# GpSimd's row gathers written out as straight code, their index columns read in place

### Which function is being tuned?

```python
x = x + xattn(layernorm(x), ctx)                 # x (2, 1024, 512), ctx (2, 2048, 384)
h = layernorm(x)
def fff(h, node_w, node_b, w1, b1, w2, b2):      # one tree: 15 nodes, 16 leaves
    cur = 0
    for _ in range(4):
        cur = 2 * cur + 1 + (h . node_w[cur] + node_b[cur] >= 0)
    leaf = cur - 15
    return relu(h @ w1[leaf] + b1[leaf]) @ w2[leaf] + b2[leaf]
q, k, v = fff(h, ...q), fff(h, ...k), fff(h, ...v)
x = x + softmax(q k^T / sqrt(512)) v
```

### What was edited?

Every `x_slot` gather of all three passes, and the key and value gathers inside the third, is an instruction of its own, without a loop. Each reads its index column in `slot_index` or `token_slot` directly. The copy, the wait for it, the four small buffers and the semaphore `index_ready` are gone. The waits for free buffers have the same meaning as before, with constants for register values; the order of the gathers is the same. Query gathers and the second batch's keys and values keep copy and loop.

```diff
-        row_index = [sb(f"row_index{i}", [P, 1], I32) for i in range(4)]
...
-            def gather_keys(t, t0=0):
-
-                n = t + t0
-                if isinstance(n, int) and n == 0:
+            def gather_keys(t):
+                if t == 0:
                     for q in range(4):
                         pool.wait_ge(y_stored[q], stored_in(2, q))
-                at_least(pool, sk_turned, n)
-                rows_of(0, kv_index[0], k_rows, kv_index_ready, n, n * 2 + 1, k_in)
-                at_least(pool, v_ready, n)
-                rows_of(1, kv_index[1], v_rows, kv_index_ready, n, n * 2 + 2, v_in)
+                at_least(pool, sk_turned, t)
+                g.indirect_dma_start(out=k_rows[:, :], out_offset=None, in_=slot_rows[0],
+                                     in_offset=bass.IndirectOffsetOnAxis(ap=token_slot[:, t:t + 1], axis=0)
+                                     ).then_inc(k_in, 16)
+                at_least(pool, v_ready, t)
+                g.indirect_dma_start(out=v_rows[:, :], out_offset=None, in_=slot_rows[1],
+                                     in_offset=bass.IndirectOffsetOnAxis(ap=token_slot[:, NT + t:NT + t + 1], axis=0)
+                                     ).then_inc(v_in, 16)
 
             for f in range(F):
                 n0 = SLOT_TILES * f
                 pool.wait_ge(tables_ready, 1 if f == 0 else F)
-
-                def gather(j, q):
-                    at_least(pool, slot_turned, j + (n0 - 3))
-                    at_least(pool, slot_in[q], (j + (n0 - q)) * 4)
-                    g.tensor_copy(row_index[q][:, :], slot_index[:, ds(j + f * HI_PAD, 1)]).then_inc(index_ready, 1)
-                    wait_apart(pool, index_ready, j + (n0 + 1))
+                for j in range(SLOT_TILES):
+                    q = (j + n0) % 4
+                    at_least(pool, slot_turned, j + n0 - 3)
+                    at_least(pool, slot_in[q], 16 * ((j + n0) // 4))
                     g.indirect_dma_start(out=x_slot[q][:, :], out_offset=None, in_=norm_rows,
-                                         in_offset=bass.IndirectOffsetOnAxis(ap=row_index[q][:, 0:1], axis=0)
+                                         in_offset=bass.IndirectOffsetOnAxis(
+                                             ap=slot_index[:, j + f * HI_PAD:j + f * HI_PAD + 1], axis=0)
                                          ).then_inc(slot_in[q], 16)
-
-                def step(m, q):
-                    if not isinstance(m, int) or m < SLOT_TILES:
-                        gather(m, q)
-
-                walk(pool, step, n0, key_tile=gather_keys if f == F - 1 else None)
-
+                    if f == F - 1 and j >= 6 and j % 4 == 2:
+                        gather_keys((j - 6) // 4)
+            gather_keys(TQ - 1)
...
             with pool.Fori(0, TQ) as n:
                 gather_query(n + 1)
-                gather_keys(n, TQ)
+                more_keys(n)
```

More of the change, by code:

```diff
@@ L372, in build @@
         hT_ones = sem("hT_ones")
-        index_ready = sem("index_ready")
         slot_in0 = sem("slot_in0")
@@ L1931, in gather_query, with more_keys @@
                 rows_of(F - 1, q_index, q_rows, q_index_ready, n, n + 1, sq_in)
+            def more_keys(t):
+                pool.wait_ge(sk_turned, t + TQ)
+                rows_of(0, kv_index[0], k_rows, kv_index_ready, t + TQ, t * 2 + 1, k_in)
+                pool.wait_ge(v_ready, t + TQ)
+                rows_of(1, kv_index[1], v_rows, kv_index_ready, t + TQ, t * 2 + 2, v_in)
             gather_query(0)
```

### What did one profiled run look like?

The page is one execution under the profiler, slowest core; times in us unless marked ns, Lnnn a source line. Parts: engine busy times, 40 slices in busy tenths (PEclk is TensorE's granted clock), DMA queues, the critical chain, the costliest instruction groups (busy, mean ns, idle before and its releaser), DMA issues.

```text
span 1001.1 us, 17826 instructions
## 1 busy us (share of the span) xinstructions
PE 893.0 (89%) x4901; PEld 741.3 (74%) x4902; DVE 572.5 (57%) x1234; ACT 365.3 (36%) x708; POOL 288.2 (29%) x399
## 2 busy tenths in 40 slices
PE   5889999999889999999505999998988499999998
PEld 4468999999869999998403776776766388888886
DVE  3874555555875444444397887786766344443332
ACT  2433222222342222222232776776555132222221
POOL 0440111112071111111255554565564232210000
PEclk9999999999999999999656998998999799999999
DMA  7431111112441111103603998897777333321211
GB/s 247 138 100 38 58 58 58 58 58 73 132 131 43 43 42 42 42 31 116 138 3 102 288 296 245 290 291 237 234 216 214 105 87 102 105 84 64 63 63 53
DMA packets 62890, 119.87 MB, mean 120 GB/s; under 512 B 7923, under 2 KB 24457, under 8 KB 62854
## 3 DMA queue, kind: packets, MB, share of 16 engines
q1 hardware_dynamic: 51574, 82.45, 25.0%
q0 software_dynamic: 11280, 36.97, 13.4%
HBM read 82.23 MB, written 36.96 MB: 119 GB/s over the span
## 4 chain that ended last, share of the span: by engine, by line
PE 74%; DVE 9%; issue 6%; DMA 4%; POOL 3%; ACT 2%; SPq 1%; DVEq 0%; ACTq 0%; POOLq 0%
PE pS L423 7%; PE pS L425 7%; PE pS L424 7%; PE pZ L423 7%; PE pZ L425 7%; PE pZ L424 7%; PE pT L994 6%; PE pS L986 3%; PE pS L1004 3%; PE pT L789 3%; POOL x_slot L1915 2%; PE pE L842 1%; PE pT L1046 1%; PE pS L1005 1%; DVE c_norm L1415 1%
## 5 line engine op out<-in xcount | busy, mean ns | idle before, releaser
L1915 POOL DMA_INDIRECT x_slot<-norm_rows,row_index x93 | 98.1, 1055 | 64.3 <-POOL row_index L1913 54.6
L994 PE MATMUL pT<-x_slotT,w_leaf 128*64 128x128 f32 x744 | 108.8, 293 | 2.0 <-ACT x_slotT L1247 2.0
L994 PEld LDWEIGHTS pT<-x_slotT,w_leaf 128*64 128x64 f32 x744 | 85.1, 145 | 19.1 <-issue 14.2
L423 PE MATMUL pZ<-ctx_hi,PT_hi 128*128 128x384 f32 x256 | 90.0, 352 | 0.0
L424 PE MATMUL pZ<-ctx_lo,PT_hi 128*128 128x384 f32 x256 | 86.7, 339 | 0.0
L425 PE MATMUL pZ<-ctx_hi,PT_lo 128*128 128x384 f32 x256 | 86.6, 338 | 0.0
L423 PE MATMUL pS<-ctxT_hi,q_hi 128*128 128x512 f32 x192 | 80.0, 417 | 1.3 <-DVE q_lo L1399 1.3
L425 PE MATMUL pS<-ctxT_hi,q_lo 128*128 128x512 f32 x192 | 76.1, 396 | 0.0
L424 PE MATMUL pS<-ctxT_lo,q_hi 128*128 128x512 f32 x192 | 75.8, 395 | 0.0
L986 PE MATMUL pS<-ident,x_slot 128*128 128x128 f32 x372 | 61.0, 291 | 15.1 <-DMA x_slot<-norm_rows,row_index 14.8
L1440 DVE TENSOR_TENSOR PT_lo<-pT,PT_hi 128x512 fp32r<-128x512 f32 x64 | 44.0, 691 | 50.0 <-ACT PT_hi L1139 49.9
(11 more groups left out here) (255 smaller groups left out, 2035.8 us busy)
## 6 DMA issues: line engine op xcount, KB each, us to landing
slot_rows<-y_slot SPq DMA_DIRECT2D x93, 256.0 KB, 4.2
c_raw<-in_ctx_dram SPq DMA_DIRECT2D x80, 192.0 KB, 2.9
x_raw<-in_x_dram SPq DMA_DIRECT2D x16, 256.0 KB, 2.7
x_res<-in_x_dram SPq DMA_DIRECT2D x16, 256.0 KB, 2.7
mid_rows<-x_mid SPq DMA_DIRECT2D x16, 256.0 KB, 2.0
norm_rows<-x_norm SPq DMA_DIRECT2D x16, 256.0 KB, 2.0
mid_tile<-mid_rows SPq DMA_DIRECT2D x16, 256.0 KB, 2.8
out_dram<-out_tile SPq DMA_DIRECT2D x16, 256.0 KB, 2.0
```

Source lines behind the costliest of these rows:

```text
L423: pe.matmul(dst, left[0], right[0], start=first, stop=False)
L994: last = pe.matmul(pT[q][0:HID, 0:P], w1_leaf[q][:, k * HID:(k + 1) * HID], x_slotT[q][:, k * P:(k + 1) * P], start=k == 0, stop=k == KD - 1)
L1915: g.indirect_dma_start(out=x_slot[q][:, :], out_offset=None, in_=norm_rows, in_offset=bass.IndirectOffsetOnAxis(ap=row_index[q][:, 0:1], a ...
```

### What were the times without the change?

| | |
|---|---|
| time, median of 3 runs | 1002.0 us (1001.63 to 1002.22) |
| the profiled execution's own time | 1002.94 us |
| its span | 1001.1 us |
| busy: PE, DVE, ACT, POOL | 893.0, 572.5, 365.3, 288.2 us |
| `x_slot` gathers on POOL (L1915) | 93, of 1055 ns each |
| chain that ended last, by engine | PE 74%, DVE 9%, issue 6%, DMA 4%, POOL 3% |
| 560 to 610 us (first pass): PE busy, granted clock, DMA share | 48.27 us, 1.00, 0.98 at 309 GB/s |
| 720 to 775 us (third pass): PE busy, granted clock, DMA share | 47.23 us, 0.94, 0.71 at 218 GB/s |

### Faster or slower?

Change in run time: -1.2%.

| | before | after |
|---|---|---|
| time, median | 1001.82 us (4 runs, 1001.21 to 1002.22) | 989.06 us (4 runs, 988.92 to 992.45) |
| ratio | | 0.9881, 95% interval 0.986 to 0.9903 |
| span of the profiled execution | 1001.1 us | 987.2 us |
| its own time | 1002.94 us | 989.0 us |
| busy: PE, DVE, ACT, POOL | 893.0, 572.5, 365.3, 288.2 us | 887.9, 573.9, 364.8, 254.6 us |

A turn is one round of the third pass: four tiles, one tile of keys and one of values. The turning of a tile is its transposition by TensorE. In the changed source the turning of a tile is L984 (it was L986), the gather of a tile L1913, of keys L1898, of values L1902.

A forecast was written before the change was run, and what follows sets the result against it. GpSimd's six gathers, 11.95 us a turn against TensorE's 9.1, were taken to bound the third pass. Waits of 9.6 us plus slow tiles of 4.5 made 14.1, about 13 expected: 989 us, range 984.5 to 995.

The forecast's parts named there:

- The first two passes give little: First two passes: TensorE sets the pace at 2.12 to 2.18 us a tile against GpSimd's 1.98, so little moves.
- TensorE's idle time of 9.6 us goes: Third pass: TensorE stands idle once per turn behind GpSimd's gathers, 9.6 us in five waits, to be gained.
- The slow tiles behind the waits go, 4.5 us: Third pass: TensorE works slowly after three of five stalls, about 1.5 us more each, 4.5 us to be gained.
- A gather leaves only 0.97 us, six take about 6: Third pass: each gather costs GpSimd only 0.97 us after the change, six about 6 us, under TensorE's 9.1.
- A turn of TensorE is 9.1 us: Third pass: four tiles of 2.12 us and one turning of keys of about 0.6 us, 9.1 us a turn.
- Keys and values will wait for their single buffers, the tile behind them lands in time: Third pass: key and value gathers wait for their single buffers, but the tile behind should still land in time.
- where the forecast said 280: Third pass: DMA would move about 280 GB/s instead of 218, under the 309 reached in the first pass.
- The end of the pass and the self-attention stay as they are: End of the third pass, bound by last store and query gather, and the self-attention: no change expected.
- The fear of dearer gathers: Straight code or in-place columns make gathers 2.15 us instead of 1.98; about 1007 us; chance of slower 0.05.
- The sum: Third pass: 9.6 us of waits plus 4.5 us of slow tiles, 14.1 us, of which about 13 expected.

### Why was the prediction right?

**The main cause.** The kernel became 12.8 us faster (ratio 0.9881, interval 0.986 to 0.9903) because in the third of three passes GpSimd's gathers no longer set the pace. Per four tiles it issues six gathers there (four of tiles, one of keys, one of values; such a round is called a turn). In the loop they were 1.98 us apart, 11.95 us a turn, against some 9 us of work for TensorE, which therefore waited, and ran some of the tiles behind its waits at half its clock. Afterwards the gathers were 1.25 us apart, and TensorE's turn fell to 8.97 us without a wait, 9.25 us on average. Three measurements carry it. With the first two passes put back and the third alone changed, the kernel had ratios of 0.9928 and, measured again, 0.9889; the whole change, measured beside the second of these, had 0.9899. With only the first two passes changed it was 1.0029. And with the changed third pass slowed from 1.25 to 1.66 us a gather by a fill of an unused tile ahead of each, GpSimd's turn became 10.06 us, TensorE's about 10.1 us, and the 23 tiles from tile 7 to tile 30 of the third pass took 57.9 us, where the whole change took 53.2 and 55.7 us in its two traces and the kernel before 66.8. Its ratio was 0.9942 (0.992 to 0.9964); the intervals of the whole change reach up to 0.9924, so here the trace is the better witness than the time.

**"The first two passes give little": right.** There GpSimd makes one gather per tile, 1.98 us against TensorE's 2.12, so its time was hidden. From tile 7 to tile 30 of the first pass TensorE took 51.8 us before (2.25 us a tile, a little over the forecast's 2.12 to 2.18) and 51.9 us after. The third pass begins at nearly the same time in both traces (its third tile turned at 693.01 us before, 693.51 after). Over all eight traces the third pass's first tile is turned at 688.6 to 692.3 us with loops in the first two passes and at 688.2 to 691.8 us with straight code. The times by themselves are less sharp: in one call the kernel with all passes straight (and all copies kept) was 4.2 us faster than the one with the third alone, in the other 1.8 us slower.

**"TensorE's idle time of 9.6 us goes": right, 8.4 us.** In the stretch from tile 7 to tile 30 of the third pass it was 9.7 us before and 1.3 us after. Three short waits stayed, of 0.7 us at most; the forecast allowed about 1 us for that.

**"The slow tiles behind the waits go, 4.5 us": right, 5.2 us.** Before, TensorE's granted clock in the 3.6 us behind a wait was 0.54 to 0.55 in three of five cases, nearly the whole stretch at the lower of its two levels (1.2 and 2.4 GHz): such a tile took 3.66 us against 2.12. The stretches behind the five waits (1.96, 1.23, 2.30, 1.51 and 2.60 us long), before; the granted clock is the last but two:

```profile
716.70:720.30 3.60, 3.59 (x14) 0.54 0.65 203
728.60:730.80 2.20, 2.17 (x14) 1.00 0.75 267
740.10:743.70 3.60, 3.58 (x14) 0.55 0.70 220
752.30:754.60 2.30, 2.19 (x14) 1.00 0.70 223
764.30:768.00 3.70, 3.70 (x14) 0.54 0.80 191
```

Over the stretch, the busy time for the same 345 products fell from 57.1 to 51.9 us and the clock rose from 0.92 to 1.00. The page "TensorE: Matmul & The Clock Gate" of the Trainium skill ("Part 1: The HAM clock gate") says that a hardware monitor halves the array's clock when the array has been too idle and restores it after sustained work; the trace agrees with both levels. But not each wait is followed by a fall, and length alone does not decide it: behind a wait of 2.76 us, in the run with the third pass alone changed, the clock stayed at 1.00, while behind one of 1.73 us, in the second trace of the whole change, it was 0.62 and the tile took 3.31 us. When the fill brought five waits of 0.8 to 1.4 us back, none of them cost any clock (1.00 over the stretch, 52.3 us busy). So that the slow tiles went because the long waits went is read from the traces; which waits cost the clock stays open.

**"A gather leaves only 0.97 us, six take about 6": wrong, 1.25 us and 7.5 us.** The step took the busy time of the instruction for its period. Back to back, the gathers stand 0.30 us apart though they wait for nothing that the profile shows: 0.94 + 0.30. It cost nothing here, as 7.5 us is still under TensorE's 9.0, and 1.44 us each (straight code with the copies kept, ratio 0.9888) is too. The page "DMA: Bandwidth & Descriptors" of the Trainium skill ("Latency and other measured facts") gives about 1 us to the first byte of a DMA issued by GpSimd and puts it down to GpSimd's making of the descriptors; the 0.94 to 0.97 us that GpSimd is busy with a gather are of that size, though no run here shows the first byte.

**"A turn of TensorE is 9.1 us": nearly.** It measured 8.97 us where no wait fell into it, four tiles of 2.12 us and the keys; from a turning of keys to the tile behind it are 0.43 us (723.76 to 724.19), not 0.6.

**"Keys and values will wait for their single buffers, the tile behind them lands in time": right.** GpSimd waits about 1.1 us and 1.0 to 1.2 us a turn for them, and of the tiles behind only three were late, by 0.2 to 0.7 us. The margin is narrow: from issue to landing a tile's gather now took 5.4 us (median of this stretch), against 4.2 before. **DMA** moved 270 GB/s in that stretch (0.92 of its time), where the forecast said 280.

**"The end of the pass and the self-attention stay as they are": right.** From the turning of tile 30 of the third pass to the last instruction it was 228.8 us before and 228.3 us after.

**The fear of dearer gathers did not come true:** straight code reading the column in place took 0.94 us a gather, against 0.97 through the copied index.

**Which half of the change did it: the writing out.** The prediction didn't part them. With all gathers written out and all copies kept, the kernel measured 988.28 us (0.9888), as good as both together. The loop cost 0.54 us a gather (0.81 us from copy to gather, 0.27 in straight code), the copy only 0.19. What in the loop costs it stays open: the wait on a register's value, the counting instruction behind it, or both; none was run by itself. A loop that reads its column in place was not tried either.

**The sum.** 8.4 + 5.2 = 13.6 us of the span's 13.9, against 9.6 + 4.5 = 14.1 us, less about 1 for short waits, in the forecast, and 989.06 us against 989. The closeness is partly luck: measured again the same kernel had a median of 992.33 us, and the kernel before spread from 997.1 to 1005.3 us over the runs of the experiments.

### What carries over to other kernels?

Look for the stage in which an engine that is idle on average has the longest turn: GpSimd was busy 29% of the span here and still bound one pass. Compare the sums per turn, issue gaps included, and take from the bound engine only until its turn is under its neighbour's: 1.44 us a gather was as good as 1.25. A wait on TensorE can cost more than its length, as the work behind it may run at half the clock: with 8.4 us of waits went 5.2 us of busy time. It need not: with the gathers slowed by a fill, 5.5 us of waits came back and no slow tile with them.

### What did the runs show of the hardware beyond that?

- Ready gathers in straight code are 1.25 us apart on GpSimd, 0.94 busy and 0.30 in which nothing shown is waited for. A 128x512 fill of 0.54 us put in between lengthened the distance by only 0.41 us, to 1.66: the fill starts as the gather ends, and 0.17 us are left between the fill and the next gather.
- GpSimd instructions that lie beside long VectorE operations on the routing tables were stretched: a gather at 535.97 us took 2.62 us instead of 0.94 while VectorE built a 128x2048 table of one-hots from 535.49 to 537.77 us; before, the copy at the same place took 2.12 us instead of 0.19. In both kernels this lay ahead of TensorE's need. Only the overlap is shown; that it was the cause was not tried.
- A gather can land late: in one execution TensorE waited 2.76 us for one, and the DMA engines were busy throughout the 3.3 us around it though they moved 147 GB/s, against 269 right after.
